# A weight stream laid out partition by partition instead of transfer by transfer

### What does this kernel compute?

```python
x0 = jnp.concatenate([u, it, num_vec, cat_vec], axis=-1)   # (1024, 2624)
x = x0
for i in range(Wc.shape[0]):                # 4 weights of 2624 x 2624
    x = x0 * (x @ Wc[i] + bc[i]) + x
h = jax.nn.relu(x0 @ W0 + b0)               # 2624 x 1024
for i in range(Wh.shape[0]):                # 3 weights of 1024 x 1024
    h = jax.nn.relu(h @ Wh[i] + bh[i])
x_final = jnp.concatenate([x, h], axis=-1)
return jax.nn.sigmoid(x_final @ Wf + bf)
```

### Which lines change?

The stream becomes a two-dimensional array of 128 rows, one for each partition. A partition's rows of all tiles stand one behind the other, in the order of use. A transfer of columns a to b reads from each of the 128 rows its own piece; neighbouring pieces lie 1,043,360 bytes apart (260,840 columns of 4 bytes). A full cross-layer tile still has 128 pieces of 10,496 bytes. Nothing else of the device program changes.

```diff
-    AT_STREAM.append(AT_STREAM[-1] + P * len(_ph.tiles[_t]) * _ph.width(_t))
+    AT_STREAM.append(AT_STREAM[-1] + len(_ph.tiles[_t]) * _ph.width(_t))
...
-                    src = stream[AT_STREAM[i] + P * a:AT_STREAM[i] + P * b].rearrange("(p c) -> p c", p=P)
+                    src = stream[:, AT_STREAM[i] + a:AT_STREAM[i] + b]
                     sp.dma_start(slot(raw, i, a, b), src).then_inc(loaded(i, a)[0], 16)
...
-        blocks += [tile[:, a:b].reshape(-1) for a, b in ph.transfers(t)]
-    stream = np.concatenate(blocks)
+        blocks.append(tile)
+    stream = np.concatenate(blocks, axis=1)
```

### What did one profiled run look like?

The page is one execution under the profiler, slowest core; times in us unless marked ns, Lnnn a source line. Parts: engine busy times, 40 slices in busy tenths (PEclk is TensorE's granted clock), DMA queues, the critical chain, the costliest instruction groups (busy, mean ns, idle before and its releaser), DMA issues.

```text
span 421.7 us, 4567 instructions; the slowest of 8 cores (417.9 to 421.7 us)
## 1 busy us (share of the span) xinstructions
PE 383.6 (91%) x1806; PEld 323.4 (77%) x1806; DVE 331.5 (79%) x241; ACT 274.1 (65%) x227; POOL 52.2 (12%) x37
## 2 busy tenths in 40 slices
PE   0777579999989999999998999999999898999997
PEld 0455258889868998999986998998987665888876
DVE  1577768678787897788997697797888798799796
ACT  2666556566564864868866565965776776676663
POOL 3888830000000000101110000200000000000000
PEclk9999779999998999999998999999999996999999
DMA  8999999999999999999999999999999999999990
GB/s 213 327 307 319 254 350 338 333 347 334 347 335 334 344 328 336 341 329 340 336 346 334 331 341 343 338 336 336 326 353 337 335 321 345 326 318 325 336 319 9
DMA packets 20446, 135.45 MB, mean 321 GB/s; under 512 B 2645, under 2 KB 3046, under 8 KB 9286
## 3 DMA queue, kind: packets, MB, share of 16 engines
q1 hardware_dynamic: 19502, 134.19, 95.1%
q0 software_dynamic: 896, 0.92, 1.4%
q10 hardware_dynamic: 28, 0.05, 0.0%
HBM read 135.03 MB, written 0.13 MB: 321 GB/s over the span
## 4 chain that ended last, share of the span: by engine, by line
PE 61%; DMA 29%; DVE 4%; ACT 3%; issue 1%; SPq 1%; ACTq 0%; DVEq 0%
PE ps L642 57%; DMA raw<-stream 29%; DVE w_lo L563 4%; ACT w_hi L449 3%; PE ps L593 1%; PE ps L600 1%; DVE x L491 1%; SPq L341 0%; PE ps L614 0%; PE ps L704 0%; PE ps L764 0%; PE ps L697 0%; DVE x L508 0%; PE ps L820 0%; SPq L314 0%
## 5 line engine op out<-in xcount | busy, mean ns | idle before, releaser
L563 DVE TENSOR_TENSOR w_lo<-raw,w_hi 128x2624 fp32r<-128x2624 f32 (+9 forms) x150 | 291.9, 1976 | 72.8 <-ACT w_hi L449 69.5
L449 ACT CAST w_hi<-raw 128x2624 fp32r<-128x2624 f32 (+9 forms) x150 | 243.0, 1645 | 97.1 <-DMA raw<-stream 94.4
L642 PE MATMUL ps<-w_hi,xT_hi 128*128 128x438 f32 (+3 forms) x252 | 60.6, 375 | 1.7 <-ACT w_hi L449 1.7
L642 PE MATMUL ps<-w_hi,xT_lo 128*128 128x438 f32 (+3 forms) x252 | 59.2, 369 | 0.0
L642 PE MATMUL ps<-w_lo,xT_hi 128*128 128x438 f32 (+3 forms) x252 | 58.2, 364 | 0.0
L642 PE MATMUL ps<-w_hi,x0T_hi 128*128 128x512 f32 (+4 forms) x194 | 57.2, 372 | 0.1
L642 PE MATMUL ps<-w_hi,x0T_lo 128*128 128x512 f32 (+4 forms) x194 | 56.3, 367 | 0.0
L642 PE MATMUL ps<-w_lo,x0T_hi 128*128 128x512 f32 (+4 forms) x194 | 51.1, 375 | 2.9 <-DVE w_lo L563 2.8
L642 PEld LDWEIGHTS ps<-w_hi,xT_hi 128*128 128x128 f32 (+1 forms) x252 | 45.8, 192 | 6.6 <-issue 4.0
L642 PEld LDWEIGHTS ps<-w_hi,xT_lo 128*128 128x128 f32 (+1 forms) x252 | 48.0, 195 | 2.9
L642 PEld LDWEIGHTS ps<-w_lo,xT_hi 128*128 128x128 f32 (+1 forms) x252 | 46.1, 189 | 4.2 <-DVE w_lo L563 1.5
(11 more groups left out here) (73 smaller groups left out, 185.9 us busy)
## 6 DMA issues: line engine op xcount, KB each, us to landing
raw<-stream SPq DMA_DIRECT2D x60, 1312.0 KB, 18.7
raw<-stream SPq DMA_DIRECT2D x23, 1024.0 KB, 16.6
raw<-stream SPq DMA_DIRECT2D x28, 512.0 KB, 16.7
raw<-stream SPq DMA_DIRECT2D x4, 1280.0 KB
raw<-stream SPq DMA_DIRECT2D x3, 656.0 KB
raw<-stream SPq DMA_DIRECT2D x2, 867.0 KB, 13.4
raw<-stream SPq DMA_DIRECT2D x6, 289.0 KB, 15.6
raw<-stream SPq DMA_DIRECT2D x2, 704.0 KB, 16.0
```

Source lines behind the costliest of these rows:

```text
L449: nc.scalar.copy(slot(w_hi, i, a, b), slot(raw, i, a, b)).then_inc(s_hi, 1)
L563: nc.vector.tensor_tensor(slot(w_lo, i, a, b), slot(raw, i, a, b), slot(w_hi, i, a, b), ALU.subtract).then_inc(s_lo, 1)
L642: return nc.tensor.matmul(ps[:, ph.bank0 + c, 0:n], st[where, pos, :], moving[where, a:a + n], start=start, stop=stop, skip_group_check=ph ...
```

### How fast was the old version?

| what | before |
|---|---|
| median of 3 runs | 420.61 us |
| the profiled execution's own time | 423.5 us |
| its span on the profiled core, the slowest | 421.7 us |
| spans of the 8 cores | 417.9 to 421.7 us |
| busy: TensorE matmuls, VectorE, ScalarE | 383.6, 331.5, 274.1 us |
| HBM read | 135.03 MB, mean 321 GB/s |

### Faster or slower?

The edit cost 1.1% of the run time.

The changed kernel takes 425.16 us (median of 5 runs, 423.24 to 428.07) against 420.61 us (median of 5, 419.95 to 420.93). The ratio is 1.0111, with a 95% interval of 1.009 to 1.0132: slower by 1.1%, some 4.6 us.

A forecast was written before the change was run, and what follows sets the result against it. The prediction took the weight transfer rate as the bound, with TensorE close behind. A rate loss of 0.4% times a little over 3 us gave 1.3 us, on 420.6 us 421.9 us, range 417.5 to 431 us.

The forecast's parts named there:

- The kernel hangs closely on the transfer rate: Whole weight stream: DMA engines busy at 1.00 from 20 to 340 us; a slower stream costs 1.2 to 4 us per cent.
- the chain's transfer share alone, 29%: Chain that ended last: transfers 29%, TensorE 61%; gives the lower figure, 1.2 us for each per cent.
- The rate falls by 0.4%: Weight transfers: scattered reading loses 0.4% in rate, times a little over 3 us, 1.3 us; an estimate without a row.
- Packets stay the same in number: Weight transfers: rows stay long, so the packet count is expected to stay at 19,502.
- The lower addresses still differ, so the pitch is harmless: Rows read side by side: pitch 5,216 bytes short of a mebibyte, so they still start at different low addresses.
- the rival of a rate 3% lower: Weight reads: rows of one bank disturb each other, 3% in rate, end near 432 us; no chance of its own.
- The way to the other side: Weight reads: scattering relieves crowded memory by 2.5%, 3 us off the chain's transfers, end at 417.6 us; chance of faster 0.22.

The follow-up runs named there:

- the rotated kernel: Against the changed kernel: same pitch, tile i stored and read 9 x (i mod 8) rows further down, in an array of 191 rows; ratio 1.0637, mean span 436.43 us.

### Why the prediction held its range and missed the size

**The main cause.** The new layout makes the weight stream slower, and the kernel hangs on the stream. On chips where the kernel before had the same mean span, the 16 DMA engines together moved 341.3 GB/s between 60 and 290 us before and 339.2 after, and 335.8 against 329.3 between 290 and 400 us: 0.6% and 1.9% less. That is 1.4 us of the first stretch's 230 us and 2.1 us of the second's 110; the other 1.1 us of the 4.6 arise before and behind these stretches (the first 15 MB alone were 0.6 us late). The last weights landed at 404.2 us instead of 399.3 (from the first report of the first transfer, on the cores whose records are complete), and the end followed them at nearly the same distance, 15.5 and 15.7 us. With the late tiles alone read dense as before the late rate went back to 336.5; with the early tiles alone read dense the early rate went back to 341.0. The kernel before, run in the changed kernel's place, took 414.95 us against 414.93, and the granted clock of the compared cores was 0.98 on both sides, so this is the layout. The chips don't explain it: on the three used, the kernel before had mean spans of 414.90, 414.95 and 414.93 us.

**How the rate is lost.** Mostly as idle time of the DMA engines. The mean engine spent 396.5 us on the weights' queue before and 396.6 after, while the mean span of those cores went from 414.9 to 419.6 us. So it was off that queue for 18.4 us before and 23.0 us after. Between 60 and 290 us the DMA share fell from 1.00 to 0.99, between 290 and 400 us from 0.996 to 0.982. That is more than the early loss of 0.6%, and 1.4 of the late 1.9%. Mostly one engine at a time idles: from 290 to 400 us exactly 15 of the 16 were at work for 24% of the time, in the kernel before for 15%. The rest of the late loss is dearer packets: those of 8192 bytes went from 381 to 390 ns and those of 4096 from 195 to 197, while those of 10,496 bytes, which fill the early part, got cheaper, 494 to 491 ns.

Why the engines idle is open. One candidate is the spread among the 16: a transfer counts as landed only with its last engine, and with a ring of 7 slots an engine that is ahead can run out of transfers. The spread did grow: for the 28 transfers of 512 KB late in the run the last engine reported on average 4.3 us after the first before and 5.7 us after. But the other kernels do not bear it out as the measure of the loss. With the late tiles read dense the late rate was that of before (336.5) although the spread in these same transfers was again 5.7 us, and with all starts padded to 64 bytes it was 5.1 us at a late rate of only 331.3. What the spread does go with is which core is slowest, and the slowest core is the metric: in the first profile of the changed kernel the three cores with a mean spread of 8.0, 12.2 and 9.8 us ended at 424.1 to 426.3 us, the five with 3.7 to 6.8 us at 419.1 to 420.6. Over the 66 cores of all traces, each against its kernel's mean, this link is loose (a correlation of 0.5).

**What in the layout does it.** Two things, either of which is nearly enough. With nothing scattered and only 32 unread bytes put behind each row, so that every second row starts off 64 bytes, the kernel took 4.6 us more than before, the whole loss. That the starts do this and not the gaps is likely, but not isolated: rows 51 to 84 kB apart that all started on 64 bytes read at the full early rate, 341.0 GB/s. With the rows a megabyte apart but all starts on 64 bytes the kernel took 3.4 us more. The two don't add up: together, in the change, they took 4.6 us. Why either costs anything is open.

The Trainium skill, "DMA: Bandwidth & Descriptors", section "How a descriptor splits into AXI transactions", says that a descriptor which does not start on 256 bytes begins its reads at the boundary below and fetches bytes that it does not use. The 4.6 us for the 32 bytes go in that direction, but no longer packet was seen: 492 ns for 10,496 bytes there, 494 ns in the kernel before. And with the rows a megabyte apart and every start on 512 bytes, where nothing would be fetched unused by that rule, the kernel still took 3.3 us more than before. The same page of the Trainium skill, section "Latency and other measured facts", reports that 4 KiB added to a pitch of 4 MiB restored the full rate. Here the pitch is 5,216 bytes short of a mebibyte and the rate is still 0.6% and 1.9% down; a pitch of exactly a mebibyte was not run.

**Point by point.**

- *The kernel hangs closely on the transfer rate, 1.2 to 4 us for each per cent.* Right in kind, a little low in size. The mean rate fell by about 1% (0.6% in 230 us and 1.9% in 110 us) and the mean span grew by 4.6 us, about 4.5 us for each per cent; the forecast took a little over 3. Counting the chain's transfer share alone, 29%, would have been far too little.
- *The rate falls by 0.4%, worth 1.3 us.* This is the term that was mis-sized. The rate fell by 0.6% early and 1.9% late, 1.0% on the mean, worth 4.6 us. The estimate had no row behind it and was one number for the whole run; the part with rows of 4 and 8 kB loses three times as much as the part with rows of 10 kB. Its reason for the direction was the starts off 64 bytes, and the runs speak for it: 32 bytes behind each row cost 4.6 us in the dense layout.
- *Packets stay the same in number.* Right, 19,502.
- *The lower addresses still differ, so the pitch is harmless.* Only partly. With all starts aligned the megabyte still cost 3.4 us, though far less than the rival of a rate 3% lower, which would have ended near 432 us.
- *The way to the other side: scattering relieves a crowded stretch of memory.* It did not. Packets of 10,496 bytes got 0.6% to 1.5% cheaper, but those of 8192 bytes 1.2% to 2.1% dearer, and the engines' busy time stayed the same while their idle time grew.
- *421.9 us, range 417.5 to 431.* Measured 425.16: inside, in the direction forecast, with three and a half times the forecast change. That it lies inside owes much to the width of the range, 13.5 us, since the loss in rate was a guess.

The profile before was a little misleading too. Its cores spanned 417.9 to 421.7 us and ran at 338 GB/s between 60 and 290 us, and that execution took 423.5 us where the timed ones took 420.6. Set beside the profile after, it hid the early part of the loss: the mean rate up to 290 us was 338.2 GB/s in the one and 338.5 in the other. Why that execution read more slowly than the later ones of the same kernel (341.3) is open.

### What carries over to other kernels?

Where a stream keeps all DMA engines busy from start to end, a layout that moves the same bytes in the same packets can still cost a per cent: keep a transfer's rows dense, and start them on round addresses. Here the late stage, with rows of 4 and 8 kB, lost most; whether for their length or because their starts were the least even was not taken apart. Look at the DMA share in the second decimal and, for the slowest core, at the spread between a transfer's first and last engine, not only at the mean packet. And when every variant comes out slower, run the unchanged kernel in a variant's place before explaining anything.

### What did the runs show that was not expected?

- Unread padding is not free: 32 bytes behind each dense row cost 4.6 +- 0.4 us of 414.9, though the profile counts the same 135.03 MB read.
- Moving each tile's rows to other regions of the array, at the same pitch, took the early rate from 339 to 331 GB/s and the late one from 329 to 311, and the kernel to 436.4 us.
- In the kernel with only the late tiles scattered, the two cores of a pair drew apart: 415.5 and 422.8, 413.7 and 422.0 us in one execution, and 5.2 us on the mean of 15 pairs, against 2.2 us in the kernel before.
- A slow stream does not need a wide spread: the slowest compared core of the rotated kernel, at 438.0 us, had a mean spread of only 4.0 us.
